# A graph layer and a mixture of experts on one core: the gate's logits with the gate's weights stationary

### What is the reference?

```python
x = x + gat_block(layernorm(x), edge_index)       # ends with elu and a layer norm
h = layernorm(x)
logits = h @ gate_w + gate_b                      # 6250 x 8
probs = softmax(logits); idx = argmax(probs); prb = probs[idx]
pos = running count of rows of the same expert - 1
kept = pos < capacity
y = (relu(buf[idx, pos] @ w1 + b1) @ w2 + b2) * prb * kept
x = x + y
```

### What was edited?

The gate's weights become the stationary operand: for each k, `gw[:, k, :]` (128 rows, 8 columns) is loaded and the up to 256 turned columns of a pair pass by. The result has the eight logits on the partitions, in bank 2 or 3. ScalarE copies these eight rows to SBUF (`copy_lt`), and TensorE turns them back into bank 4, tile by tile (`back`). `back(g - 2)` stands behind `logits(g - 1)` in TensorE's order, and `copy_lt(g - 1)` behind `copy_xt(g)` in ScalarE's. VectorE now waits for `w_b` in place of `w_l`.

```diff
--- before.py
+++ after.py
@@ -1110,6 +1110,7 @@
             exb = ohf[:, 6 * D:12 * D].rearrange("p (r d) -> p r d", r=3)
             gn = xf3[:, 0:8 * D].rearrange("p (r i d) -> p r i d", r=4, i=2)
             xt2 = xf3[:, 8 * D:12 * D].rearrange("p (r d) -> p r d", r=2)
+            lt = xf3[:, 12 * D:14 * D].rearrange("p (r c) -> p r c", r=2)
             xl = Gf[:, 0:NB * D].rearrange("p (t d) -> p t d", d=D)
             extra = Gf[:, 0:NB * 4].rearrange("p (t c) -> p t c", c=4)
             lns, lnb = (ohTf[:, 2048 + i * D:2048 + (i + 1) * D] for i in range(2))
@@ -1158,7 +1159,7 @@
             v_var, a_std, a_p = (sem3(n) for n in ("v_var", "a_std", "a_p"))
             r_den, r_o1, r_o2, r_ex, r_v, r_st = (sem3("r_" + n) for n in "den o1 o2 ex v st".split())
             q_g, q_xl, q_m, q_x1, q_st = (sem3("q_" + n) for n in "g xl m x1 st".split())
-            w_t, w_tc, w_l, p_cs = (sem3(n) for n in "w_t w_tc w_l p_cs".split())
+            w_t, w_tc, w_l, w_lt, w_b, p_cs = (sem3(n) for n in "w_t w_tc w_l w_lt w_b p_cs".split())
             s_ln = sem3("s_ln")
             XT = 13
             s_xr = [sem3(f"s_xr{i}") for i in range(-(-NB // XT))]
@@ -1260,6 +1261,12 @@
                     wait_for(act, w_l, g - 1)
                     act.copy(xt2[:, g % 2, 0:(b - a) * D], bank[g % 2][:, 0:(b - a) * D]).then_inc(w_tc, 1)
 
+                def copy_lt(g):
+                    a, b = pair(g)
+                    act.wait_ge(w_l, g + 1)
+                    wait_for(act, w_b, g - 1)
+                    act.copy(lt[0:NX, g % 2, 0:(b - a) * P], bank[2 + g % 2][0:NX, 0:(b - a) * P]).then_inc(w_lt, 1)
+
                 for g in range(NG):
                     exp_o(g)
                     if g == HG + 4:
@@ -1272,6 +1279,9 @@
                     if g + AHEAD < NG:
                         norm_v(g + AHEAD)
                     copy_xt(g)
+                    if g > 0:
+                        copy_lt(g - 1)
+                copy_lt(NG - 1)
                 deviation(3)
 
                 act.wait_ge(v_dl, 1)
@@ -1316,17 +1326,27 @@
                 def logits(g):
                     a, b = pair(g)
                     pe.wait_ge(w_tc, g + 1)
+                    wait_for(pe, w_lt, g - 1)
+                    turned = xt2[:, g % 2, 0:(b - a) * D].rearrange("p (t k c) -> p t k c", k=KD, c=P)
+                    for k in range(KD):
+                        mm = pe.matmul(bank[2 + g % 2][0:NX, 0:(b - a) * P], gw[:, k, :], turned[:, :, k, :],
+                                       start=(k == 0), stop=(k == KD - 1))
+                    mm.then_inc(w_l, 1)
+
+                def back(g):
+                    a, b = pair(g)
+                    pe.wait_ge(w_lt, g + 1)
                     for t in range(a, b):
-                        for k in range(KD):
-                            mm = pe.matmul(bank[4][:, t * NX:(t + 1) * NX], xt2[:, g % 2, (t - a) * D + k * P:(t - a) * D + (k + 1) * P],
-                                           gw[:, k, :], start=(k == 0), stop=(k == KD - 1))
-                    mm.then_inc(w_l, 1)
-
-                for g in range(NG + 1):
+                        mm = pe.transpose(bank[4][:, t * NX:(t + 1) * NX], lt[0:NX, g % 2, (t - a) * P:(t - a + 1) * P], ident[0:NX, 0:NX])
+                    mm.then_inc(w_b, 1)
+
+                for g in range(NG + 2):
                     if g < NG:
                         turn(g)
-                    if g > 0:
+                    if 0 < g <= NG:
                         logits(g - 1)
+                    if g > 1:
+                        back(g - 2)
                 pe.wait_ge(v_first, 1)
                 pe.matmul(bank[4][:, 0:NE], tri_b, first_b.rearrange("p t e -> p (t e)"), start=True, stop=True)
                 pe.matmul(bank[5][:, 0:NE], ones_b, first_b.rearrange("p t e -> p (t e)"), start=True,
@@ -1456,7 +1476,7 @@
                 dve.wait_ge(s_par, 32)
                 chained(dve.tensor_tensor(tot, over_e(nmr), over_t(cs), ALU.mult))
                 chained(dve.tensor_tensor(tot, tot, over_t(gb), ALU.add))
-                dve.wait_ge(w_l, NG)
+                dve.wait_ge(w_b, NG)
                 chained(dve.tensor_tensor(L, bank[4][:, 0:NE].rearrange("p (t e) -> p t e", e=NX), over_e(rs), ALU.mult))
                 chained(dve.tensor_tensor(L, L, tot, ALU.add))
                 chained(dve.tensor_reduce(mx[:, :], L, AX_X, ALU.max))
```

### Where does the old version spend its time?

The page is one execution under the profiler, slowest core; times in us unless marked ns, Lnnn a source line. Parts: engine busy times, 40 slices in busy tenths (PEclk is TensorE's granted clock), DMA queues, the critical chain, the costliest instruction groups (busy, mean ns, idle before and its releaser), DMA issues. The chain is left out here.

```text
span 1785.1 us, 43193 instructions
## 1 busy us (share of the span) xinstructions
PE 1425.7 (80%) x11513; PEld 1070.8 (60%) x11513; DVE 1276.9 (72%) x4193; ACT 968.9 (54%) x2680; POOL 933.3 (52%) x994
## 2 busy tenths in 40 slices
PE   5815878778777777887778877868559999999997
PEld 4614666666666666666666665528537666676665
DVE  6445898888888887998888987798725354453534
ACT  3565777777777767777767766326321322213121
POOL 0175777777777777777777774160023332323211
PEclk9957999989899998999898988985579999999999
DMA  6353444444444444444444442422245222203300
GB/s 214 109 148 86 110 109 108 108 108 108 107 110 108 108 108 110 108 109 109 108 108 108 109 109 67 145 91 93 55 134 164 73 71 82 82 30 87 79 0 7
DMA packets 134238, 177.86 MB, mean 100 GB/s; under 512 B 59637, under 2 KB 103392, under 8 KB 133980
## 3 DMA queue, kind: packets, MB, share of 16 engines
q0 software_dynamic: 44352, 120.54, 25.9%
q1 hardware_dynamic: 89180, 55.68, 10.7%
q10 hardware_dynamic: 576, 0.39, 0.1%
HBM read 156.46 MB, written 29.27 MB: 104 GB/s over the span
## 5 line engine op out<-in xcount | busy, mean ns | idle before, releaser
L663 POOL DMA_INDIRECT G<-table,srcs x784 | 757.3, 966 | 254.0 <-issue 196.7
L814 PE MATMUL bank<-x_sb,oh 128*128 128x264 f32 x1968 | 552.9, 430 | 17.6 <-DVE x_sb L1030 15.6
L814 PEld LDWEIGHTS bank<-x_sb,oh 128*128 128x128 f32 x1968 | 392.4, 210 | 106.5 <-issue 34.6
L1030 DVE TENSOR_TENSOR x_sb<-G,bank 128x1024 f32<-128x1024 f32 x246 | 291.9, 1214 | 7.2 <-ACT bank L693 3.7
L1658 ACT ACTIVATE G<-bank,b1s 128x465 f32<-128x465 f32 (+1 forms) x128 | 85.2, 667 | 327.3 <-PE bank L1619 321.5
L725 ACT ACTIVATE dist<-iota_n,drel 128x128 bf16<-128x128 f32 x820 | 248.9, 397 | 0.0
L1587 POOL DMA_INDIRECT out<-ohT,tabs x64 | 67.3, 1051 | 289.9 <-DVE ohT L1715 278.9
L772 PE MATMUL bank<-ident,scm 128*96 128x128 f32 x82 | 26.1, 319 | 151.7 <-ACT scm L687 125.7
L1053 DVE TENSOR_TENSOR acc<-acc,bank 128x264 f32 x246 | 104.9, 426 | 52.1 <-PE bank L814 32.7
L1677 DVE COPY oh<-bank 128x512 f32<-128x512 f32 x32 | 20.7, 686 | 163.7 <-PE bank L1609 163.7
L709 ACT COPY ohT<-bank 128x768 bf16<-128x768 bf16 x164 | 122.8, 802 | 0.9 <-PE bank L783 0.9
(11 more groups left out here) (265 smaller groups left out, 2456.7 us busy)
## 6 DMA issues: line engine op xcount, KB each, us to landing
G<-table,srcs POOLq DMA_INDIRECT x784
acc<-in_L_ffn_w SPq DMA_DIRECT2D x8, 1024.0 KB, 7.5
table<-hrow SPq DMA_DIRECT2D x49, 132.0 KB, 1.7
out<-rows_d SPq DMA_DIRECT2D x1, 6250.0 KB
rows_d<-acc SPq DMA_DIRECT2D x6, 1024.0 KB, 4.6
G<-in_x SPq DMA_DIRECT2D x3, 1664.0 KB, 16.9
w1f<-in_L_ffn_w SPq DMA_DIRECT2D x4, 1024.0 KB, 5.2
w2f<-in_L_ffn_w SPq DMA_DIRECT2D x4, 1024.0 KB, 7.9
```

The lines of the kernel that those rows point to most:

```text
L663: pool.indirect_dma_start(Gf2[:, o:o + ROW], None, table, bass.IndirectOffsetOnAxis(srcs[:, w * SUB + j:w * SUB + j + 1], 0)).then_inc(s_g ...
L814: mm = pe.matmul(bAG[(r + u) % 2][:, 0:ROW], oh[:, r % 2, j, :], W[:, j * ROW:(j + 1) * ROW], start=(s == 0), stop=(s == SUB - 1))
L1030: dve.tensor_tensor(W4[:, u * SUB:(u + 1) * SUB].rearrange("p s h g -> p (s h) g")[:, :, 0:HC], g, e.unsqueeze(2).to_broadcast([P, SUB * H ...
```

### How long did it take before?

| | before |
|---|---|
| time, median of 3 runs | 1784.17 us (1783.4 to 1788.81) |
| the profiled execution, its own time | 1786.84 us |
| its span | 1785.1 us |
| mean granted TensorE clock | 0.901 |
| TensorE matmul busy | 1425.7 us (80%) |
| VectorE busy | 1276.9 us (72%) |
| ScalarE busy | 968.9 us (54%) |
| GpSimd busy | 933.3 us (52%) |

### Faster or slower?

The edit saved 0.58% of the run time.

The kernel takes 1775.57 us (median of 5 runs, 1771.76 to 1776.62) in place of 1784.17 us (5 runs, 1783.4 to 1788.81): a ratio of 0.9942, 95% interval 0.9928 to 0.9957, or 8.6 us less. The profiled execution took 1776.62 us, its span is 1774.9 us and its mean granted clock 0.915 (0.901 before).

What follows compares the result with a forecast made beforehand. TensorE was taken to bound the stage before, ScalarE after, at about 1.9 us a pair. About 13.7 us saved, less 1.5 and 2.5, left 9.7 us: 1774.5 us, range 1770 to 1785.

Steps and rivals of the forecast that it cites:

- That TensorE set the pace before: In the stage of turns and logits, TensorE is busy all 10.00 us at clock 0.50, one pair taking 2.45 us.
- That the clock would rise: In the changed stage, TensorE's clock rises from 0.50, as it stood at 1.00 in the first stage's like mix.
- The other side: In the changed stage, the clock stays at 0.50, a pair costs 3.0 us, the kernel ends at 1798 us; slower 0.10.
- The price of a new pair: TensorE's time for a pair in the changed stage: 1.5 us at full clock, 3.0 at half.
- The pace of the stage: In the changed stage, ScalarE needs about 1.9 us a pair, VectorE 1.86; 25 pairs save about 13.7 us.
- The cost of the low clock at the start: First pairs of the changed stage, still at the low clock: about 1.5 us off the saving.
- The longer way from the last pair: Stage's end, from the last pair through copy, product, copy and turn back: about 2.5 us off the saving.
- first term: Saving from the pace in the stage: 25 pairs at 0.55 us each, about 13.7 us.
- the two costs: Taken from the saving: about 1.5 us for the first pairs at low clock, about 2.5 us after the last pair.

### Why was the prediction right?

The prediction was 1774.5 us in a range of 1770 to 1785; measured were 1775.57 us.

**The main cause.** The kernel became 8.6 us faster because, with the wide products in place of the narrow ones, TensorE's clock rose from 0.50 to 1.00 (1.2 to 2.4 GHz) over nearly the whole stage, which took TensorE from 2.45 to 1.76 us a pair, below VectorE's 1.86. The stage shrank from 61.4 to 49.6 us. It was not the form. At either clock the new form costs TensorE more than the old one: at full clock 1.76 us against 1.28 us, the latter measured on the kernel before with two 512-column products a pair added as extra work whose result nobody reads, which raised the clock to 1.00, took 1.72 us of a pair of 3.0 and left the rest for the old turns and narrow passes (the eight-column products); at half clock 2.85 us against 2.45, the former in the changed kernel's first full pair, which has no turn back in it yet. Timeline of the changed kernel:

```profile
1215.85 0.72 PEld L1322 LDWEIGHTS bank<-ident,acc 128*128 128x128 f32 x4 [0.93 <-DVE acc L1444]
...
1216.89 1.88 PE L1332 MATMUL bank<-x_sb,gw 128*8 128x256 f32 x4
...
1218.70 0.72 PEld L1322 LDWEIGHTS bank<-ident,acc 128*128 128x128 f32 x4 [0.85 <-issue]
```

Two things stay open. The changed kernel both adds two products of 256 columns a pair and drops the narrow passes with their 128-column weight loads. Halving those passes alone left the clock at 0.50, and adding two 512-column products alone raised it; whether 256 columns would have done so with the narrow passes in place was not run. Nor did any run keep the new form at half clock through the whole stage.

**That TensorE set the pace before** was right. With half of the narrow passes left out, the clock stayed at 0.50, a pair fell to 1.86 us, the stage to 47.7 us and the kernel to 1771.12 us, 13.2 us less than the 1784.28 us of the kernel before beside it.

**That the clock would rise** was argued from the program's first stage, which has nearly the new mix of turns and products and ran at 1.00. That held. The Trainium skill, "TensorE: Matmul & The Clock Gate", section "What's actually happening", says that the throttled state is the default and that activity releases it. The trace agrees only if activity is not read as the busy time of the profile: before, TensorE was busy 10.00 of every 10 us from 1220 to 1270 us and stayed at 0.50.

**The other side, a clock that stays at 0.50**, did not come, but it was a real risk. Adding one fp32 product of 256 columns a pair to the old kernel left the clock at 0.50 and took it to 1807.53 us; two bf16 products left it there too and took it to 1794.4 us.

**The price of a new pair**, 1.5 us at full clock, was too low: it is 1.76 us. The products take 0.96 us, the turns 0.58 (0.44 was expected), the turns back 0.22. This did no harm, since VectorE's 1.86 us lies above it.

**The pace of the stage**, forecast as 1.9 us by ScalarE, is 1.86 by VectorE; ScalarE keeps up with 1.76, because its steps, 1.09 + 0.56 + 0.36 = 2.01 us in sum, overlap by 0.25. With about 0.27 us of VectorE's statistics a pair left out, the pace fell to 1.76 us, so VectorE was the limit, by 0.09 us a pair.

**The cost of the low clock at the start**, forecast as 1.5 us, was 0.6. TensorE fell behind in its first pairs (2.85 and 2.74 us), but VectorE waited only 0.56 us, once, for what hung on that, and TensorE, at 1.76 us a pair, had caught up by about 1243 us. **The longer way from the last pair**, forecast as 2.5 us, cost 1.2. In the changed kernel 3.35 us pass from the end of VectorE's last sum (1257.75 + 0.40) to ScalarE's square root `rs` at 1261.50 us; in the kernel before with half of the narrow passes left out, where VectorE sets the pace too, it is 2.18 us (1256.20 + 0.43 to 1258.81). The changed kernel:

```profile
1222.71 0.69 DVE L1437 TENSOR_TENSOR x_sb<-x_sb,ohT 128x512 f32<-128x512 f32 x1 [0.56 <-ACT x_sb L1254]
...
1257.75 0.40 DVE L1444 TENSOR_TENSOR acc<-x_sb,G 128x256 f32<-128x256 f32 x1
...
1261.34 0.25 ACT L1268 COPY x_sb<-bank 8x128 f32<-8x128 f32 x1 [0.39 <-PE bank L1332]
1261.50 0.33 ACT L1247 ACTIVATE rs<-var,epst 128x49 f32<-128x49 f32 x1
...
1261.87 0.47 DVE L1385 RECIPROCAL rs<-rs 128x49 f32<-128x49 f32 x1 [1.56 <-ACT rs L1247]
```

The kernel before with half of the narrow passes:

```profile
1256.20 0.43 DVE L1424 TENSOR_TENSOR acc<-x_sb,G 128x256 f32<-128x256 f32 x1
...
1258.81 0.34 ACT L1246 ACTIVATE rs<-var,epst 128x49 f32<-128x49 f32 x1 [0.41 <-DVE var L1360]
```

The way that ends last is not the logits and their turn back, as forecast, but ScalarE's order: the square root needs no logit, yet stands behind the last copy of logits, and VectorE waited 1.56 us for it. The last turn back ended at about 1261.87 us, 1.9 us before VectorE used the logits. Putting the square root before the last copies was not tried.

**The sum.** The forecast took 13.7 us for the pace less 1.5 and 2.5, which is 9.7. The stage with half of the narrow passes left out was 13.7 us shorter (61.4 to 47.7), as much as the first term; the two costs came to about 1.8 us in place of 4.0, and the stage gave 11.8. The profiled spans differ by 10.2 us and the medians by 8.6; the difference lies outside the stage, in the spread of runs and perhaps in up to 1 us of the last part. So the forecast was right in its mechanism and its first term, but that 9.7 came so near to 8.6 is partly luck: the costs were taken about 2 us too high, and about 3 us of the stage's gain did not show in the medians.

### What carries over to other kernels?

Where TensorE looks fully busy with narrow passes, read the granted clock of that stretch before counting passes: here 2.45 us a pair at half clock were 1.28 us at full clock. A form that streams more columns can win although it costs more at the same clock, but only if it does raise the clock, so price it at both levels, and look for a stretch of the same kernel with a like mix to see which level it will get. And ask what the next engine's own pace is: it caps the gain, here at 1.86 us a pair, and everything that TensorE saves below that is worth nothing. Look also at what stands behind the new steps in each engine's order at the stage's end: here it was a step that needed none of them.

### What did the runs show of the hardware?

TensorE can have an unbroken row of records for about 60 us and stay at the 1.2 GHz level throughout: turns of 128 columns and fp32 passes of eight columns did so before, and still did with a 256-column fp32 product or two 256-column bf16 products added per pair. With two 512-column fp32 products per pair, or with the changed kernel's two products of 256 columns and no narrow passes, the clock went from 0.50 to 1.00 within the first 10 us of the stage and stayed there to its end. Which of the changed kernel's two differences would have been enough is not shown.

The narrow fp32 passes follow the clock: eight of them with their 128-column weight loads took about 1.55 us at 0.50 (kernel before) and about 0.8 us at 1.00 (between the 512-column products).
